# A graph layer on one core: loading, ranking and placement in one block, the norm's scaling on ScalarE, degree one-hots from 16-bit operands

## The edit

The three blocks become one, so the engines no longer meet between them, and semaphores order what needs it. The norm's scaling moves from VectorE to ScalarE, tile by tile inside the ranking; ScalarE makes the first six masks before it. The fills of the ranking move ahead of the statistics. The scatters wait for the edges' slots and no longer for the tables behind them. In the degree stage all operands of the one-hots are 16-bit tensors in SBUF, edges' columns are adjacent and nodes lie 34 elements apart, VectorE does all loop flags, and TensorE reads both operands of its products at a step of 34 elements.

```diff
-BY_ACT = 18
+LOW_PARTS = ((0, 60), (60, 111), (111, P))
...
-    k.loop = k.work[:, hots:hots + EC]
+    k.loop16 = k.work[:, hots:hots + EC].bitcast(F16)[:, 0:EC]
+    k.low16 = k.edge[11].bitcast(F16)[:, 0:EC]
+    k.high16 = k.slot_row[:, :].bitcast(F16)[:, 0:EC]
...
 # load: VectorE no longer scales
-            with dve.Fori(0, TILES // 7) as q:
-                for i in range(7):
-                    t = bass.ds(q * 7 + i, 1)
-                    dve.tensor_scalar(k.acc[:, t, 0:D], k.acc[:, t, 0:D], k.mean[:, t], k.rstd[:, t],
-                                      ALU.subtract, ALU.mult).then_inc(s_done, 1)
-            dve.wait_ge(s_done, TILES)
+        dve.scalar_tensor_tensor(out=k.shift, in0=k.mean[:, :], scalar=-1.0, in1=k.rstd[:, :], op0=ALU.mult, op1=ALU.mult
+                                 ).then_inc(s_var, 1)
...
 # rank_edges: fills, a function of its own now
+    def constants(dve):
+
+        dve.memset(k.slot_dst[:, :].bitcast(F32), 0.0).then_inc(s_zero, 1)
+        dve.memset(zeros, 0.0).then_inc(s_link, 1)
+        dve.memset(zrow, 0.0).then_inc(s_link, 1)
+        dve.memset(packs, 0.0).then_inc(s_link, 1)
+        dve.wait_ge(k.s_w, k.weights)
+        dve.tensor_tensor(k.rb[:, :], k.rb[:, :], k.bfc[:, :], ALU.add).then_inc(s_link, 1)
+        n[0] = 4
...
 # rank_edges, VectorE, behind the slots of the edges
         link(dve.tensor_copy(spot, high))
+        dve.sem_inc(k.s_spotted, 1)
...
 # rank_edges, ScalarE (distance and find as before)
+        def scale(t):
+            one = k.acc[:, t, 0:D]
+            act.activation(one, one, ACT.Identity, scale=k.rstd[:, t:t + 1], bias=k.shift[:, t:t + 1]).then_inc(k.s_normed, 1)
+        act.wait_ge(context.s_preset, 6)
+        act.wait_ge(k.s_const, 3)
+        act.wait_ge(k.s_key, 13)
+        distance(0)
+        for q in range(EARLY_PAIRS):
+            distance(q + 1)
+            find(q)
+        k.deviation(act)
+        act.wait_ge(k.s_var, 8)
+        for t in context.pair(0):
+            scale(t)
+        for q in range(PAIRS):
+            for t in context.pair(q + 1):
+                scale(t)
+            for t in context.pair(q):
+                context.keep(act, t)
+            if EARLY_PAIRS <= q + AHEAD < PAIRS:
+                if q + AHEAD < PAIRS - 1:
+                    distance(q + AHEAD + 1)
+                find(q + AHEAD)
...
 # place: one block
         def _(dve):
+            loading.vector(dve)
+            ranking.constants(dve)
+            loading.statistics(dve)
+            ranking.vector(dve)
             for i in range(PAIRS):
                 placing.degree_hots(dve, i)
-                placing.loops_by_vector(dve, i)
...
         def _(pool):
+            loading.gpsimd(pool)
+            ranking.gpsimd(pool)
+            pool.wait_ge(ranking.s_empty, 16)
+            pool.wait_ge(k.s_spotted, 1)
             placing.scatter(pool)
...
 # degree stage
-        self.lo_hot = [hots[:, b * DEG * P:(b + 1) * DEG * P].rearrange("p (c n) -> p c n", c=DEG) for b in range(2)]
+        self.lo_hot = [hots[:, b * DEG * P:(b + 1) * DEG * P].rearrange("p (n c) -> p n c", c=DEG) for b in range(2)]
...
+    def spread_numbers(self, act):
+        for numbers, (at, end) in zip(self.numbers, LOW_PARTS):
+            row = self.k.iota[:, at:end].rearrange("p (n a) -> p n a", a=1).to_broadcast([P, end - at, DEG])
+            act.activation(numbers, row, ACT.Copy).then_inc(self.s_deg, 1)
...
+        for part, (first, last) in enumerate(LOW_PARTS):
+            if i == 0:
+                dve.wait_ge(self.s_deg, part + 1)
+            dve.tensor_tensor(self.lo_hot[b][:, first:last, 0:n], self.numbers[part][:, :, 0:n],
+                              column(self.k.low16, last - first), ALU.is_equal).then_inc(self.s_hot, 1)
+            if part == 0:
+                dve.tensor_tensor(self.hi_hot[b][:, 0:TILES, 0:n], self.numbers[0][:, 0:TILES, 0:n],
+                                  column(self.k.high16, TILES), ALU.is_equal).then_inc(self.s_hot, 1)
+        dve.wait_ge(self.s_hot, 4 * (i + 1))
+        dve.tensor_tensor(self.hi_hot[b][:, TILES:2 * TILES, 0:n], self.hi_hot[b][:, 0:TILES, 0:n],
+                          column(self.k.loop16, TILES), ALU.mult).then_inc(self.s_loop, 1)
...
-            mm = pe.matmul(self.k.bank[4][:, 0:2 * TILES], self.lo_hot[b][:, c, :], self.hi_hot[b][:, c, :],
+            mm = pe.matmul(self.k.bank[4][:, 0:2 * TILES], self.lo_hot[b][:, :, c], self.hi_hot[b][:, :, c],
                            start=at + c == 0, stop=at + c == EC - 1)
```

More of the change, by code:

```diff
@@ L111, in allocate @@
     k.own = sb("own", [P, TILES])
+    k.shift = k.own[:, :]
     k.stats = sb("stats", [P, TILES, 6])
@@ new lines, in load, with sync @@
+    sem = k.sem
+    k.s_w, k.weights = sem("w_loaded"), 16 * 13
+    s_x, s_e, s_pad = sem("x_loaded"), sem("e_loaded"), sem("pad_zeroed")
+    s_key, s_stats, s_var, s_sqrt, k.s_normed = (sem(f"norm_{x}") for x in ("edge_keys", "stats", "var", "sqrt", "done"))
+    k.s_key, k.s_var = s_key, s_var
+    sm = k.small
+    def sync(sp):
+        for edge, name in ((k.edge[7], "src"), (k.edge[8], "dst")):
+            sp.dma_start(edge.bitcast(I32)[:, 0:FULL], a[name][0:EP * FULL].rearrange("(p c) -> p c", c=FULL)
+                         ).then_inc(s_e, 16)
+        sp.wait_ge(s_pad, 3)
+        for edge, name in ((k.edge[7], "src"), (k.edge[8], "dst")):
+            sp.dma_start(edge.bitcast(I32)[0:REST, FULL:FULL + 1], a[name][EP * FULL:EDGES].rearrange("(p c) -> p c", c=1)
+                         ).then_inc(s_e, 16)
+        for q in range(XPARTS):
+            at, end = x_part(q)
+            sp.dma_start(k.acc[:, at:end, 0:D], a["x"][at * P:end * P, :].rearrange("(t p) d -> p t d", p=P)
+                         ).then_inc(k.rows_moved[q], 16)
+        sp.dma_start(k.acc[0:LAST, TILES - 1, 0:D], a["x"][(TILES - 1) * P:NODES, :]).then_inc(s_x, 16)
+        sp.wait_ge(s_x, 16)
@@ new lines, in scalar, with get @@
+    def scalar(act):
+        def get(to, of):
+            act.dma_start(to, of).then_inc(k.s_w, 16)
+        get(k.Wqkv[:, :, :, :], a["L0_mix_W_qkv"].rearrange("(k p) (c n) -> p k c n", p=P, c=3))
+        get(k.Wout[:, :], a["L0_mix_W_out"])
+        rows = [(k.bias[0], "L0_gnn_b1"), (k.bias[1], "L0_gnn_b2"), (k.bias[2], "L0_gnn_b3"),
+                (k.rb, "L0_mix_b_out"), (k.bfc, "L0_gnn_bfc"), (k.br, "L0_ffn_br")]
+        for to, name in rows:
+            n = a[name].shape[0]
+            get(to[:, :], a[name].rearrange("(a n) -> a n", a=1).to_broadcast([P, n]))
+        get(k.Wr[:, :, :], a["L0_ffn_Wr"].rearrange("(k p) n -> p k n", p=P))
+        for to, name in ((k.gamma, "L0_ffn_gamma"), (k.beta, "L0_ffn_beta")):
+            for c in range(KD):
+                get(to[:, c:c + 1], a[name][c * P:(c + 1) * P].rearrange("(p n) -> p n", n=1))
+        assert k.weights == 16 * (7 + len(rows))
@@ new lines, in deviation, with gpsimd @@
+    def deviation(act):
+        act.wait_ge(s_var, 6)
+        act.activation(k.rstd[:, :], sm[:, 4, :], ACT.Sqrt, bias=k.eps[:, 0:1], scale=1.0 / D).then_inc(s_sqrt, 1)
+    k.deviation = deviation
+    def gpsimd(pool):
+        pool.memset(k.ident[:, :], 0.0).then_inc(k.s_const, 1)
+        pool.memset(k.lower[:, :], 1.0).then_inc(k.s_const, 1)
+        pool.memset(k.ones[:, :], 1.0)
+        pool.memset(k.eps[:, 0:1], EPS)
+        pool.memset(k.eps[:, 1:2], EPS * EPS)
+        for row in (k.iota16, k.iota):
+            pool.iota(row[:, :], pattern=[[1, row.shape[1]]], base=0, channel_multiplier=0,
+                      allow_small_or_imprecise_dtypes=True)
+        pool.wait_ge(k.s_const, 2)
+        pool.affine_select(out=k.ident[:, :], in_=k.ident[:, :], compare_op=ALU.not_equal, fill=1.0, base=0,
+                           pattern=[[-1, P]], channel_multiplier=1)
+        pool.affine_select(out=k.lower[:, :], in_=k.lower[:, :], compare_op=ALU.is_gt, fill=0.0, base=0,
+                           pattern=[[1, P]], channel_multiplier=-1).then_inc(k.s_const, 1)
@@ new lines, in vector, with link @@
+    def vector(dve):
+        dve.memset(k.acc[:, TILES - 1, 0:D], 0.0).then_inc(s_pad, 1)
+        dve.memset(k.edge[7].bitcast(I32)[:, FULL:EC], NO_TILE * P).then_inc(s_pad, 1)
+        dve.memset(k.edge[8].bitcast(I32)[:, FULL:EC], 0).then_inc(s_pad, 1)
+        hi, lo, key = k.edge[10], k.low16, k.slot_row[:, 0:EC]
+        equal, packed = k.edge[1], k.edge[6].bitcast(I32)
+        val = k.edge[2]
+        src, dst, tmp = (k.edge[i].bitcast(I32) for i in (7, 8, 9))
+        keyed = [0]
+        def link(ins):
+            keyed[0] += 1
+            ins.then_inc(s_key, 1)
+            dve.wait_ge(s_key, keyed[0])
+        dve.wait_ge(s_e, 64)
+        link(dve.tensor_scalar(tmp, src, SHIFT, None, ALU.logical_shift_right))
+        link(dve.tensor_copy(hi, tmp))
+        link(dve.tensor_tensor(equal, src, dst, ALU.is_equal))
+        link(dve.scalar_tensor_tensor(out=hi, in0=equal, scalar=float(LOOP), in1=hi, op0=ALU.mult, op1=ALU.add))
```

(246 more changed lines are left out.)

348 lines of the change are left out of this document (33 added, 315 removed).

## The program it belongs to

```python
edge_index = jnp.stack([src, dst])
xn = _layernorm(x, axis=-1)
x = x + _L0_gnn_ref(xn, edge_index, ...) + _L0_mix_ref(xn[None], ...)[0]
x = x + _L0_ffn_ref(_layernorm(x, axis=-1)[None], ...)[0]

# in the graph part, three convolutions:
deg = jax.ops.segment_sum(jnp.ones_like(row, dtype=jnp.float32), row, num_segments=n_nodes)
dinv = jax.lax.rsqrt(deg)
norm = dinv[row] * dinv[col]
msg = h[col] * norm[:, None]
out = jax.ops.segment_sum(msg, row, num_segments=n_nodes)
```

## Where the time went without the edit

| what | value |
|---|---|
| median of 3 runs | 4506.63 us (4504.83 to 4509.47) |
| the profiled execution | 4501.89 us, span 4500.2 us |
| busy over the span | PE 83%, DVE 61%, ACT 47%, POOL 67% |
| first scan of the ranking (L597) | starts at 59.46 us |
| first one-hot of the degree stage (L913) | starts at 220.56 us |
| last one-hot product seen by VectorE (L948) | 407.83 us |
| L922, loop flags, 784 elements | 983 ns |
| L822, 880 16-bit elements by a scalar | 465 ns |
| L930, loop flags on ScalarE | 450 instructions, 104.4 us |

### Its profile

The page is one execution under the profiler, slowest core; times in us unless marked ns, Lnnn a source line. Parts: engine busy times, 40 slices in busy tenths (PEclk is TensorE's granted clock), DMA queues, the critical chain, the costliest instruction groups (busy, mean ns, idle before and its releaser), DMA issues. The chain is left out here.

```text
span 4500.2 us, 75353 instructions
## 1 busy us (share of the span) xinstructions
PE 3740.8 (83%) x12655; PEld 1899.3 (42%) x12656; DVE 2736.6 (61%) x5270; ACT 2117.0 (47%) x5763; POOL 3006.9 (67%) x3107
## 2 busy tenths in 40 slices
PE   3676998878778777799999999789999998679993
PEld 1354444444444444233333333233434444356662
DVE  8798888444444444466666666466666666554445
ACT  2266998444444444344444444345454544323221
POOL 1377776777777777577777777577777777444441
PEclk9788999799999999999999999999999999889997
DMA  2001001444444444577777777577777787611115
GB/s 83 0 2 58 0 1 33 122 132 128 131 130 130 132 127 131 167 219 220 221 221 218 221 218 222 172 217 222 221 220 221 221 257 220 192 57 61 60 58 191
DMA packets 274236, 658.90 MB, mean 146 GB/s; under 512 B 62155, under 2 KB 116362, under 8 KB 274156
## 3 DMA queue, kind: packets, MB, share of 16 engines
q0 software_dynamic: 191264, 556.55, 42.2%
q1 hardware_dynamic: 72096, 90.33, 5.9%
q10 hardware_dynamic: 10796, 11.14, 0.7%
HBM read 592.93 MB, written 65.78 MB: 146 GB/s over the span
## 5 line engine op out<-in xcount | busy, mean ns | idle before, releaser
L1339 POOL DMA_INDIRECT sb_work<-feats,sb_index x2424 | 2323.5, 959 | 811.5 <-issue 670.8
L1425 PE MATMUL bank<-sb_work 128*128 128x512 f32 (+1 forms) x4848 | 2089.4, 551 | 297.1 <-DMA sb_work<-feats,sb_index 250.7
L1364 DVE TENSOR_TENSOR sb_acc<-sb_acc,bank 128x512 f32 (+1 forms) x2424 | 1447.7, 597 | 1098.0 <-PE bank L1425 736.7
L1425 PEld LDWEIGHTS bank<-sb_work 128*128 128x128 f32 x4848 | 844.7, 195 | 1353.1 <-DVE sb_acc L1364 642.7
L1472 ACT ACTIVATE sb_work<-sb_iota,sb_slot_row 128x128 f32<-128x128 f32 x2424 | 769.9, 388 | 271.4 <-PE bank L1425 261.4
L1456 ACT ACTIVATE sb_index<-sb_slot_dst 128x8 int32 (+1 forms) x306 | 61.1, 202 | 1072.9 <-PE bank L1425 1062.9
L886 POOL DMA_INDIRECT slots<-sb_work x410 | 405.9, 990 | 130.0 <-issue 121.9
L1159 PE MATMUL bank<-sb_wts,sb_stage 128*128 128x512 f32 (+1 forms) x1176 | 451.2, 527 | 2.2 <-ACT sb_stage L1128 2.2
L1475 ACT ACTIVATE sb_work<-sb_work,sb_ones 128x512 f32<-128x512 f32 x606 | 437.3, 722 | 19.7
L855 PE MATMUL bank<-sb_work 128*128 128x440 f16 x1700 | 331.6, 351 | 25.5 <-DVE sb_work L822 13.1
L1159 PEld LDWEIGHTS bank<-sb_wts,sb_stage 128*128 128x128 f32 x1176 | 226.3, 193 | 203.1 <-issue 188.8
(11 more groups left out here) (294 smaller groups left out, 3024.5 us busy)
## 6 DMA issues: line engine op xcount, KB each, us to landing
sb_work<-feats,sb_index POOLq DMA_INDIRECT x2424, 3.6
feats<-sb_acc SPq DMA_DIRECT2D x98, 256.0 KB, 3.7
sb_work<-results SPq DMA_DIRECT2D x6, 1792.0 KB, 16.6
slots<-sb_work POOLq DMA_INDIRECT x410, 2.1
feats<-sb_acc SPq DMA_DIRECT2D x1, 6272.0 KB, 22.6
resid<-sb_mixing SPq DMA_DIRECT2D x49, 128.0 KB, 1.9
sb_stage<-resid SPq DMA_DIRECT2D x49, 128.0 KB, 3.5
y_rows<-sb_wts SPq DMA_DIRECT2D x49, 128.0 KB, 3.4
```

The source lines that it names most:

```text
L1339: pool.indirect_dma_start(out=self.ring[:, s, 0:self.width], out_offset=None, in_=k.feats[self.layer][:, :], in_offset=bass.IndirectOffset ...
L1364: dve.tensor_tensor(k.acc[:, bass.ds(t, 1), 0:self.width], k.acc[:, bass.ds(t, 1), 0:self.width], k.bank[j % self.BANKS][:, 0:self.width]. ...
L1425: pe.matmul(k.bank[j % self.BANKS][:, 0:self.width], self.hot[:, j, :], self.ring[:, j, 0:self.width], start=True, stop=True).then_inc(sel ...
```

## Expected

The scatters were to bind once the degree stage shortened: their 35 us earlier end plus the 7 us by which they were early, less a few, gave a 39 us gain and 4468 us, range 4450 to 4500 us.

## Timing with the edit

The edit cost 0.56% of the run time.

The changed kernel took 4530.77 us (median of 5 runs, 4526.83 to 4534.69) against 4504.83 us for the kernel before on the same chip: a ratio of 1.0056, 95% interval 1.0041 to 1.0071, slower. The profiled execution has a span of 4528.9 us, 28.7 us more than the profiled one before.

What follows compares the result with a forecast made beforehand.

Steps and rivals of the forecast that it cites:

- the cost of TensorE's products in the new layout: Degree stage: 34 products of a pair take TensorE 1.7 us, with projections and sums a bound of 5 us a pair.
- The rival: Degree stage: TensorE reads one-hots four times slower, 10.1 us a pair, adding 66 us, ending at 4549 us; slower overall 0.18.
- the head start: Ahead of the degree stage: ranking starts about 17 us sooner, early masks save 5 us, scatters start about 35 us earlier.
- VectorE doubles its rate: Degree stage: 16-bit operands halve VectorE's 1.08 ns an element, so one-hots take about 4.5 us a pair.
- the scatters keep their length: GpSimd's 410 scatters still take 538 us, so starting about 35 us earlier they end about 35 us earlier.
- From the last scatter to VectorE's read of the slot table: End of placement: some 6 us estimated from the last scatter to a loaded slot table.

## Looking back

### Why the prediction was wrong

The forecast was 4468 us with 77% for faster; the kernel came out slower, 4530.77 us.

**The step that failed: the cost of TensorE's products in the new layout.** The prediction kept 1.7 us for the 34 products of a pair, the value of the old layout, and so took TensorE for a bound of 5 us a pair. Measured, they take 6.17 us and a pair lasts 10.2 us where it lasted 7.4 us, because TensorE streams the moving one-hot (98 columns) at a step of 34 16-bit elements. This is the main cause: with only TensorE's reads put back to adjacent elements the degree stage went from 248.6 to 111.5 us and the kernel from 4530.77 to 4475.81 us; with only the moving operand adjacent, to 4478.19 us; with only the stationary one adjacent it stayed at 4535.20 us (one run for each of the last two; in all three kernels TensorE reads the wrong elements, so their degrees are not the graph's and only their times count). The new layout gave VectorE adjacent elements and left the large step to the engine that reads the one-hots after it.

The Trainium skill, "SBUF — State Buffer", in the section "Door 1: The DMA port swizzle (why `[64,N]` ≈ `[32,N]`)", describes SBUF lines of 16 bytes and a penalty for every access that goes to a new line, with steps up to 8 16-bit elements free. The plateau from 16 bytes on fits such a line. The free range does not: read at steps that grew through the stage, with the stationary operand at step 34, a product took 66 ns at steps 1 and 2, already 99 ns at step 4, and 184 ns at step 8. The stationary operand at step 34 costs only 15 ns more.

**A part not in the sum at all: the clock.** After 6 us of slow products the granted clock falls from 2.4 to 1.2 GHz, with no gap in TensorE's records, and the 32-bit products behind them go from 1.03 to 1.91 us for four. A pair lasts 10.23 us in the changed kernel and 4.90 us with the moving operand adjacent, where the clock stays up (0.99 over the stage). Of these 5.33 us the degree products are 3.94 us and the operations behind them, which run at the lower clock, 1.39 us.

**The rival was named and nearly right in size.** The prediction priced a fourfold slower read at 10.1 us a pair and 66 us over the stage; 10.2 us and 61.3 us were measured. Part of that agreement is luck: the products were 3.6 times slower and not four, and the rest of the pair, put at 3.3 us, took 4.2 us at the lower clock. That rival ended at 4549 us, 18 us too high, mostly because it set only 24 us of gain ahead of the stage, where 36.3 us came. The 18% for slower were set without any row that bears on such a read: none of the rows it rests on shows a moving operand at a step over one element.

**Right in kind, too small: the head start.** Expected were 17 us for the start of ranking, 5 us of waits saved in it by masks made ahead, and 35 us for the scatters. Ranking started 21.0 us sooner, its loop and group steps took 14.1 us less (VectorE's waits for masks went from 11.0 us to none), and the degree stage started 36.3 us and the scatters 48.5 us sooner. With the old degree stage in the new block the kernel took 4470.71 us, 34.5 us less than before.

**Right: VectorE doubles its rate.** Expected 4.5 us a pair; the first pair took 4.49 us (184.23 to 188.72 us), a later one 4.6 us; 4352 elements took 4.68 us before, 2040 take 1.22 us now. The Trainium skill, "VectorE: DVE Perf Modes", section "Rules for kernel authors", promises 2x for a tensor-by-tensor operation on dense bf16 operands in SBUF. The operands here are fp16, and the trace agrees.

**Wrong, and hidden behind the main cause: the scatters keep their length.** The forecast let GpSimd's 410 scatters take 538 us wherever they start. In the changed kernel they took 564 us, and 566 us when TensorE's reads were put back to adjacent elements. What lengthens a scatter is a VectorE operation with both inputs in SBUF that is running when it starts. In the degree stage of the changed kernel 168 scatters start; 73 of them start inside a one-hot operation, and 69 of these take 1.12 to 1.98 us and end 0.80 to 0.85 us behind the end of that operation. The other 95, among them 19 that such an operation runs into, take 0.98 us at most. The old degree stage read its numbers from PSUM, except for the loop flags, and its scatters took 538 us in the new block too. So even with TensorE's reads adjacent the gain was 29 us (4475.81 against 4505.17 us) and not the 39 us forecast; the head start of the scatters, 13 us larger than forecast, paid for half of the 28 us that they lost. From the last scatter to VectorE's read of the slot table the prediction estimated 6 us; it was 4.3 us there (739.45 to 743.76 us). The trace of before had shown the effect, in 7 of the 14 scatters that start inside the one operation of its degree stage (L922) that reads both inputs from SBUF. One of them, in the timeline of VectorE and GpSimd:

```profile
322.48 0.97 POOL L886 DMA_INDIRECT slots<-sb_work  x1 [0.30 <-issue]
323.56 0.98 DVE L922 TENSOR_TENSOR sb_work<-sb_work 128x784 f16<-128x784 f16 x1
323.75 1.63 POOL L886 DMA_INDIRECT slots<-sb_work  x1 [0.30 <-issue]
325.68 0.97 POOL L886 DMA_INDIRECT slots<-sb_work  x1 [0.30 <-issue]
```

The Trainium skill, "SBUF — State Buffer", section "Who interferes with whom", says that a VectorE instruction with two SBUF inputs contends with GpSimd's reads; these scatters fit that.

### What to carry to other kernels

A layout has two readers: when adjacency is turned over to please VectorE, price the engine that reads afterwards, and put the short step on TensorE's moving operand; its stationary operand bore a step of 34 elements for 15 ns a product. What VectorE's rate would be if it wrote the moving one-hot in that order was not tried: the kernels with adjacent reads kept VectorE's layout. With the stationary operand at step 34, moving steps of 1 and 2 16-bit elements cost the same, and from 8 on about 2.8 times as much. And before a stage is made faster, ask what binds next: here the scatters did, so the 16-bit one-hots, even with adjacent reads, brought no more (4475.81 us) than the old ones in the same block (4470.71 us), which give the right degrees.

### What was not expected of the hardware

- With the stationary operand at step 34, a product of 98 moving 16-bit columns took 66 ns at steps 1 and 2, 99 ns at step 4, 184 ns at step 8, 187 ns at 16 and 182 ns at 34. With the moving operand adjacent, the stationary one at step 34 added 15 ns (50 to 65 ns).
- TensorE's granted clock fell from 1.00 to 0.50 directly after 6 us in which its records show it fully busy with products at step 34. With step 1 on the moving operand, and the same 32-bit products behind it, it was 0.99 over the stage. In the kernel whose moving step grew through the stage it was 1.00 over the pairs at steps 2 and 4 (210.8 to 254.7 us) and 0.83 over those at step 8 (254.7 to 295.2 us).
- An indirect DMA of GpSimd, 0.97 us at its shortest, had a median of 1.60 us while VectorE ran 16-bit operations with both inputs in SBUF back to back (the kernel with both operands adjacent), and of 0.97 us beside VectorE's operations by a scalar. In the changed kernel's degree stage it was over 1 us only where it started inside such a two-input operation, and those over 1.1 us ended 0.80 to 0.85 us behind that operation's end.

The medians in rows: the scatters by their source line, first in the degree stage of the kernel with both operands adjacent, then in the slot products of the kernel before. The durations are least, median and most, in ns:

```profile
L939 POOL DMA_INDIRECT slots<-sb_work x64: 967/1600/1889, 184.4 to 296.5; - x64
```

```profile
L886 POOL DMA_INDIRECT slots<-sb_work x245: 963/970/1379, 439.3 to 758.2; - x123
```
